# Three unused TensorE products moved from behind the bias transposes to the front of the program

**Profiler page.** How to read it: one execution, slowest core, us unless ns; L and a number is a source line. 1 busy time by engine, 2 the same in 40 slices (tenths; PEclk the granted TensorE clock), 3 DMA queues, 4 the chain that set the end, 5 groups by cost and what they waited for, 6 DMA issues and landing times.

```text
span 69.5 us, 1405 instructions; the slowest of 8 cores (68.1 to 69.5 us)
## 1 busy us (share of the span) xinstructions
PE 63.7 (92%) x434; PEld 58.2 (84%) x434; DVE 49.4 (71%) x184; ACT 40.2 (58%) x128; POOL 30.9 (44%) x51
## 2 busy tenths in 40 slices
PE   4949999999999996999999999999999999999920
PEld 4939997889879984999899999999989898988800
DVE  0043786499999849636719999989988894987450
ACT  0733025883997999997998873026030684486200
POOL 5134033538388229969892350559985000000000
PEclk9999999999999999999999999999999999999999
DMA  0777999999989720000000000000000000002534
GB/s 0 192 162 245 308 304 318 311 297 307 286 300 308 302 80 5 0 0 0 0 9 0 0 0 0 0 0 5 0 0 9 0 5 0 0 0 100 202 137 165
DMA packets 3991, 7.57 MB, mean 109 GB/s; under 512 B 400, under 2 KB 1680, under 8 KB 3984
## 3 DMA queue, kind: packets, MB, share of 16 engines
q1 hardware_dynamic: 3552, 6.70, 30.5%
q10 hardware_dynamic: 432, 0.79, 3.7%
HBM read 6.44 MB, written 1.05 MB: 108 GB/s over the span
## 4 chain that ended last, share of the span: by engine, by line
PE 78%; ACT 6%; DMA 5%; DVE 5%; issue 1%; DVEq 0%
PE bank L665 26%; PE bank L808 6%; PE bank L658 6%; PE bank L660 6%; PE bank L659 5%; DMA first<-in_all 5%; PE bank L764 4%; PE bank L865 3%; PE bank L848 3%; PE bank L859 3%; PE bank L672 3%; PE bank L836 3%; PE bank L795 3%; PE bank L801 3%; DVE X L1207 2%; PE bank L778 2%
## 5 line engine op out<-in xcount | busy, mean ns | idle before, releaser
L665 PE MATMUL bank<-xT,A 128*128 128x256 f32 x32 | 7.7, 383 | 0.0
L665 PEld LDWEIGHTS bank<-xT,A 128*128 128x128 f32 x32 | 5.8, 190 | 0.9 <-issue 0.3
L672 PE MATMUL bank<-zeros 128*128 128x128 f32 x22 | 5.2, 424 | 1.0 <-POOL zeros L282 1.0
L310 POOL TENSOR_TENSOR rstd<-wide_var,nhalf 128x4 f32<-128x4 f32 x4 | 4.2, 1056 | 4.0 <-DVE wide_var L1086 3.9
L542 ACT ACTIVATE prob<-bank,nmax 128x128 f32<-128x128 f32 x16 | 5.7, 375 | 0.1
L672 PEld LDWEIGHTS bank<-zeros 128*128 128x128 f32 x22 | 4.9, 331 | 1.0 <-POOL zeros L282 1.0
L325 POOL TENSOR_TENSOR prob<-prob,ri 128x512 f32<-128x512 f32 x4 | 4.2, 1042 | 3.2 <-DVE ri L1142 3.2
L377 POOL TENSOR_TENSOR X<-O,bias_row 128x512 f32<-128x512 f32 x4 | 5.0, 1286 | 0.7 <-ACT bias_row L419 0.7
L419 ACT ACTIVATE xT<-bank 128x512 f32<-128x512 f32 x6 | 3.6, 597 | 2.7 <-PE bank L836 2.7
L306 POOL TENSOR_TENSOR rstd<-wide_var,nhalf 128x2 f32<-128x2 f32 x4 | 2.9, 727 | 4.5 <-DVE wide_var L1070 4.5
L1207 DVE SCALAR_TENSOR_TENSOR X<-bank,ri,X 128x256 f32<-128x256 f32 x8 | 3.7, 484 | 1.7 <-PE bank L865 1.6
(11 more groups left out here) (149 smaller groups left out, 192.9 us busy)
## 6 DMA issues: line engine op xcount, KB each, us to landing
YV<-in_all SPq DMA_DIRECT2D x4, 256.0 KB, 9.5
X<-in_all SPq DMA_DIRECT2D x3, 256.0 KB, 9.1
value_w<-in_all SPq DMA_DIRECT2D x2, 384.0 KB, 10.8
out<-X SPq DMA_DIRECT2D x3, 256.0 KB, 2.2
row<-in_all SPq DMA_DIRECT2D x1, 640.0 KB, 13.8
WqT<-in_all ACTq DMA_DIRECT2D x2, 257.0 KB, 7.2
turned<-in_all SPq DMA_DIRECT2D x1, 512.0 KB, 14.5
Y1T<-in_all SPq DMA_DIRECT2D x1, 512.0 KB, 16.1
```

Of the source, the lines that this page charges most:

```text
L310: pool.tensor_tensor(rstd[g][:, PER:STATS], wide_var[g][:, PER:STATS], nhalf[:], ALU.pow).then_inc(yv_rooted, 1)
L665: last = pe.matmul(dst, lhsT, rhs, start=(k == 0), stop=(k == len(terms) - 1))
L672: pe.matmul(unused, zeros[:], zeros[:], start=True, stop=True)
```

**Starting point.**

| | us |
|---|---|
| time, median of 3 runs (lowest to highest) | 71.86 (71.68 to 72.05) |
| span of the profiled execution, its slowest core | 69.5 |
| spans of its eight cores | 68.1 to 69.5 |
| TensorE busy in the span (92%) | 63.7 |
| VectorE busy (71%) | 49.4 |
| ScalarE busy (58%) | 40.2 |
| GpSimd busy (44%) | 30.9 |

**Reference program.**

```python
def _cma(x1, x2, ...):                       # layer 0, once for each context
    x1n = _ln(x1, ln1_g, ln1_b); x2n = _ln(x2, ln2_g, ln2_b)
    q = x1n @ Wq + bq; k = x2n @ Wk + bk; v = x2n @ Wv + bv
    attn = softmax(einsum('bqe,bke->bqk', q, k) * e ** -0.5)
    return einsum('bqk,bke->bqe', attn, v) @ Wo + bo
output = out_a + out_v + text
x = _ln(output, ln_g, ln_b) @ fc_W + fc_b + output
Q = x @ Wq + bq; K = ctx @ Wk + bk; V = ctx @ Wv + bv      # layer 1
out = x + softmax(Q K^T * scale) V @ Wo + bo
```

**Change tried.** The unused products ahead of `keys(0)` become nine instead of six, and those between `turn_b1` and `multiply_A(0)` two instead of five. Their total stays eleven, and nothing else differs.

```diff
@@ -865,10 +865,10 @@
-            warm_clock(6, bank[7][:, 0:128])
+            warm_clock(9, bank[7][:, 0:128])
             keys(0)
             turn_b1()
-            warm_clock(5, bank[7][:, 0:128])
+            warm_clock(2, bank[7][:, 0:128])
             multiply_A(0)
             keys(1)
             turn_x(0)
```

**Estimate beforehand.** The slowest core bounds the time: core 1 would end about 1.0 us earlier, one like core 6 leaves 0.4, so 0.6 was taken: 71.86 - 0.6 = 71.26 us, between 70.8 and 71.9.

**Outcome.** New time over old: 0.9931, so faster.

The changed kernel takes 71.47 us (median of 11 runs) against 71.94 us for the kernel before in the same runs (11 runs): a ratio of 0.9931, with a 95% interval of 0.9905 to 0.9957. That is 0.47 us or 0.7% less.

The account below looks back on a forecast made before the run.

Parts of the forecast that it names:

- closing the gap: Ahead of keys(0) on core 1: filling TensorE's 0.92 us idle gains 0.92 us at unchanged pace, multiply_A(0) at 7.86 us.
- the clock may then also rise earlier: On core 1 without the gap: the pace may rise earlier, as on core 5, with multiply_A(0) at about 7.5 us.
- The longer front: Unused products ahead of keys(0) on core 1: three more, 1.25 us at the low pace, would last until 5.15 us.
- 1.3 us is the bound: At multiply_A(0) on core 1: the load of WqT[0] limits the gain to 8.78 - 7.5 = 1.3 us.
- core 1, 1.0 us earlier: End of core 1, the slowest at 69.5 us: it would end near core 5, about 1.0 us earlier.
- a core held elsewhere, 0.4 us: Slowest of eight cores after the change: perhaps one like core 6, at 69.1 us, which leaves a gain of 0.4 us.
- The base of the comparison between cores: Ends of cores 1, 6 and 5 in the profile before: 69.5, 69.1 and 68.5 us, the slowest core setting the time.
- cores without a gap gain nothing: Cores with no gap ahead of keys(0): no gain, since the same number of records stands ahead of multiply_A(0).
- The other way: Ahead of multiply_A(0): later keys(0), clock rising only after the WqT[0] wait, about 72.3 us; chance of slower 0.08.

**Why the prediction was right, and where it was off.**

**The direction and the main cause were right.** The change makes the kernel 0.47 us faster (71.94 to 71.47) because on the cores whose first load comes late TensorE no longer stands still ahead of keys(0), and it runs at its high pace by about 7.2 us instead of 8 us or later, so that the work up to multiply_A(0) is done at about the time when WqT[0] lands. The direct test: with nine products in front and all five behind, so with only an addition, the kernel took 71.17 us against 71.91, a ratio of 0.9902; with six in front and eight behind, the same number, it took 72.95 against 72.08, a ratio of 1.0121. The gain is on the late cores: 52 of 256 cores of the kernel before ended at 69.9 us or later, one of 80 of the changed kernel.

**The step that closing the gap gains 0.92 us at an unchanged pace, and that the clock may then also rise earlier.** Both parts showed. The gap closed to at most 0.22 us on all eight profiled cores. The longer front was to last until 5.15 us; on five cores of the changed kernel keys(0) began at 4.97 to 4.98 us and on one at 5.06, because its first record starts before the end of the last unused one. The level is read from the pace of the records, since the mean granted clock reads 1.000 even on the core of before with the gap of 0.92 us: four records of the bias transposes take 0.85 us from start to next start at the 1.2 GHz level and 0.44 us at 2.4 GHz. In the three profiled kernels with nine products in front, all 24 cores ran multiply_A(0) in 1.03 to 1.14 us, at the high level. In the four with six in front, 16 cores stood still for 0.6 us or more ahead of keys(0), and on 14 of them the low level lasted to about 8 us or longer, twice to 10; on the 16 with a shorter gap or none it had ended when multiply_A(0) began, at 6.9 to 8.1 us. The Trainium skill, "TensorE: Matmul & The Clock Gate", section "What's actually happening", says that the throttled clock is the default and that activity releases it; the trace agrees, with multiply_A(0) at 2.03 to 2.05 us on all eight cores when no unused products ran, and at 1.03 to 1.14 us with nine in front. The same section warns that the number of slow matmuls varies between runs of one kernel; here the cores of one execution differed in that way: two cores of the kernel before had gaps of 0.72 and 0.80 us and a high pace directly behind them, two others gaps of 0.92 and 0.93 us and the low pace to about 8 us or longer. What decides it on a core stays open.

**The step that WqT[0] then holds multiply_A(0) at about 7.5 us, so that 1.3 us is the bound.** The mechanism was right and the figure too low for the slowest core. 7.5 us was read from one core of one execution. In the profile after, WqT[0] let multiply_A(0) start at 7.01 us on core 1 and only at 8.20 on core 4, and `second` held keys(1) there until 10.10. This is where half of the 1.0 us went that core 1 was to gain: with only half of each WqT loaded the same change moves the time from 71.36 to 70.36 us, by 1.00 instead of 0.47 us.

**The step from core 1, 1.0 us earlier, and a core held elsewhere, 0.4 us, to a gain of 0.6.** The term was mis-sized by 0.13 us: it measured 0.47, near the 0.4 of the other core. The forecast of 71.26 us lay 0.21 us below the measured 71.47; the other 0.08 us are the base, which was taken as 71.86 us and measured 71.94 over eleven runs. Core 1 itself began multiply_A(0) at 7.01 instead of 8.78 us, but by then another core was the slowest. That the slowest core changes was the right thought; the estimate leaned too far to the core that gains.

**The base of the comparison between cores.** The spans that the sum compared (69.5, 69.1, 68.5) came from an execution faster than usual: in 32 other executions of the kernel before the slowest span was 69.6 to 70.6 us, with a median of 70.1. That 69.5 - 69.1 = 0.4 us came so near to 0.47 is in part luck, as such a difference between two cores varies from one execution to the next. After the change the profiled slowest span was 70.0 us, and the kernel was still faster.

**The step that cores without a gap gain nothing.** It fits: over all cores the median span moved only from 69.3 to 69.1 us. Core 0 of the changed kernel, whose C was made at 3.61 us, has keys(0) at 4.98 us behind the longer front group and multiply_A(0) at 7.95, held by WqT[0]. Core 5 came to the same point at 7.25 us without a wait, where core 0 of before, also without a gap and a wait, had 7.08.

**The other way, in which the clock rises only after the wait for WqT[0] and the time is 72.3 us.** It did not happen: on core 4 of the changed kernel TensorE waited 1.52 us for that load, and multiply_A(0) still ran in 1.14 us, at the high pace. It does happen with no products at all, where multiply_A(0) took 2.05 us on seven of eight cores, 2.03 on the other, and the time was 72.98 us.

**What both halves of the change do.** Taking three products away behind the biases, with six in front, also made it faster (71.53 us, ratio 0.9948), although the low pace then lasted through multiply_A(0) in 1.9 us on half of the cores. There the saved records pay, 1.25 us at the low pace against 0.9 us that multiply_A(0) takes longer. With nine in front the pace is high, and the same three products take less and fall into waits for loads on most cores. So the two halves do not add up: 0.38 and 0.74 us alone, 0.47 together. Whether nine and five is better than nine and two stays open; their intervals overlap (0.9870 to 0.9935 and 0.9905 to 0.9957).

**What to carry to other kernels.**

Unused products that raise TensorE's clock should fill the time until the first real operand arrives, on the core where it arrives latest. Behind that point the same products can cost: with six in front, three products fewer there made this kernel 0.38 us faster, and three more made it 0.87 us slower. Read how long the front lasts on all cores, and take the floor from the slowest load of any core, not from one. Before a span is used as a base, hold it against the spread of the timed runs: a profile is one execution, and here its slowest span was shorter than those of 32 others.

**What the runs showed of the hardware.**

- On 14 of the 16 cores on which TensorE paused for 0.61 to 1.67 us ahead of keys(0), it stayed at the 1.2 GHz pace for about 3 to 5.5 us behind the pause, to 8 us or later; on the other two (pauses of 0.72 and 0.80 us) the pace was high directly behind it. With nine products in front and no pause over 0.22 us the low pace ended by about 7.2 us on all 24 cores. Once the pace was high, waits of up to 1.75 us did not bring it down (six products in front and two behind, core 6: 1.75 us for WqT[0], then multiply_A(0) in 1.14 us).
- The same load of WqT[0], issued at 1.1 us on both cores, took 5.8 us on one core and 7.0 on another in one execution, and let multiply_A(0) start at 7.01 and at 8.20 us.
- The mean granted clock read 1.000 on a core whose records ran at the pace of the 1.2 GHz level for most of its first 8 us (the slowest core of the kernel before).
